# Low and high halves of the attention output made while the blocks are settled, and three row transfers a unit in place of six

## The edit

- exq and exk hold three rows for each content value (high half twice, low half once), so that a unit's key rows come in one transfer and each head's query rows in one: three transfers where six were. The projection stage stores each slot with three transfers of 256 KB instead of one of 512 KB. The maxima are taken over all KROW = 88 rows instead of 72.
- att is laid out by blocks of 256 tokens with the terms innermost, so that a turn's terms come in one transfer instead of four, now at step 6 of the turn instead of step 7. Adding is at step 7, the reciprocal at step 7; the division and the high half at step 1 of the next turn, the low half at step 2, the store of both halves at step 3. att_n holds both halves.
- The halves of Wo are made by GpSimd in the feed-forward before the attention and parked in DRAM (wo_s); in the drain both are loaded, with the settled halves of two groups, and TensorE does three of four parts of two groups' output products there (out_early).
- The last stage is in the same block as the attention; ScalarE and VectorE split nothing there. ScalarE's queue loads the residual rows.

```diff
...
 SC = float(HD + ROPE) ** -0.5
-HI_ROWS = ROPE + 2 * HD
-KROW = HI_ROWS + 4 * HD
+EX = 3 * HD
+KROW = ROPE + 2 * EX
...
-        exq = nc.dram_tensor("exq", (H, HD, 2, TOK), F32).ap()
-        exk = nc.dram_tensor("exk", (H, HD, 2, TOK), F32).ap()
-        att = nc.dram_tensor("att", (H, OR, TOK), F32).ap()
-        att_n = nc.dram_tensor("att_n", (H, HD, TOK), F32).ap()
+        exq = nc.dram_tensor("exq", (H, 3, HD, TOK), F32).ap()
+        exk = nc.dram_tensor("exk", (H, 3, HD, TOK), F32).ap()
+        att = nc.dram_tensor("att", (TC, H, HD, NTERM, TS), F32).ap()
+        att_n = nc.dram_tensor("att_n", (2, H * HD, TOK), F32).ap()
+        wo_s = nc.dram_tensor("wo_s", (2, P, DC * D), F32).ap()
...
-        VA = sbuf(set_b, "VA", [P, NT, H, VR], BF16)
+        VA = sbuf(set_b, "VA", [P, NT, H * HD, NV], BF16)
...
+                for c in range(DC):
+                    if c > 0:
+                        sp.wait_ge(wos["stored"], 32 * c)
+                    sp.dma_start(RAW[:, 0, 0:D], wo[:, D * c:D * (c + 1)]).then_inc(wos["loaded"], 16)
+                    sp.wait_ge(wos["split"], 2 * c + 2)
+                    sp.dma_start(wo_s[0, :, D * c:D * (c + 1)], wo_high[:, :].bitcast(F32)).then_inc(wos["stored"], 16)
+                    sp.dma_start(wo_s[1, :, D * c:D * (c + 1)], RAW[:, 1, 0:D]).then_inc(wos["stored"], 16)
...
+                for c in range(DC):
+                    pool.wait_ge(wos["loaded"], 16 * (c + 1))
+                    nc.gpsimd.tensor_scalar(wo_high[:, :], RAW[:, 0, 0:D], 1.0, 1.0, ALU.mult,
+                                            ALU.mult).then_inc(wos["split"], 1)
+                    pool.wait_ge(wos["split"], 2 * c + 1)
+                    nc.gpsimd.tensor_tensor(RAW[:, 1, 0:D].bitcast(F32R), RAW[:, 0, 0:D], wo_high[:, :],
+                                            ALU.subtract).then_inc(wos["split"], 1)
...
-                    sp.dma_start(ex[32 * c:32 * (c + 1), :, :, GW * g:GW * (g + 1)].rearrange("h d e t -> (h d) e t"),
-                                 b_ex[:, n % NSLOT, :, :].bitcast(F32)).then_inc(ex_stored[n % NSLOT], 16)
+                    part = ex[32 * c:32 * (c + 1), :, :, GW * g:GW * (g + 1)]
+                    for e, pair in ((0, halves_at(n)[0]), (1, 0), (2, 1)):
+                        sp.dma_start(part[:, e], b_ex[:, n % NSLOT, pair, :].bitcast(F32)).then_inc(ex_stored[n % NSLOT], 16)
...
-        o = dict((n, sem("o_" + n)) for n in ("terms_in", "recip", "sum", "total", "quotient", "settled", "wo_in",
...
-            raw = WOR[:, D * c:D * (c + 1)]
-            wh, wl = (rows_of(half(W, 0), c) for W in (WH, WL))
-            nc.vector.tensor_copy(wh, raw).then_inc(o["wo_high"], 1)
-            dve.wait_ge(o["wo_high"], c + 1)
-            nc.vector.tensor_tensor(wl, raw, wh, ALU.subtract).then_inc(o["wo_low"], 1)
...
+        o = dict((n, sem("o_" + n)) for n in ("terms_in", "recip", "sums", "quotients", "settled", "wo_in"))
+        ot_in = [sem(f"o_ot_in{g}") for g in range(G)]
+
+        def load_ot(sp, g, c0, c1, signal):
+            for e in range(2):
+                sp.dma_start(ot[g][e][:, c0:c1, :].bitcast(F32), att_n[e, P * c0:P * c1, GW * g:GW * (g + 1)].rearrange(
+                    "(c p) n -> p c n", p=P)).then_inc(signal, 16)
...
-            for h in range(4):
-                sp.dma_start(terms[32 * h:32 * (h + 1), :, :], att[bass.ds(i * 4 + (h - 4), 1)].rearrange(
-                    "h (e d) (c n) -> (h d c) e n", e=NTERM, c=TC)).then_inc(o["terms_in"], 16)
-
-        def store_quotient(sp, i):
-
-            sp.wait_ge(o["quotient"], i - 1)
-            sp.dma_start(att_n[bass.ds(i * 4 - 8, 4)].rearrange("h d (c n) -> (h d c) n", c=TC), terms[:, 0, :]
-                         ).then_inc(o["settled"], 16)
+            sp.dma_start(terms[:, :, :],
+                         att[:, bass.ds(i * 4 - 4, 4)].rearrange("c h d e n -> (h d) c (e n)")
+                         ).then_inc(o["terms_in"], 16)
...
+        def store_settled(sp, i):
+
+            sp.wait_ge(o["quotients"], i * 3 - 3)
+            sp.dma_start(att_n[:, bass.ds(i * 16 - 32, 16), :].rearrange("e q (c n) -> (q c) e n", c=TC),
+                         terms[:, 1:3, :]).then_inc(o["settled"], 16)
...
         def invert_terms(dve, i):
-            dve.wait_ge(o["terms_in"], i * 64 - 64)
+            dve.wait_ge(o["terms_in"], i * 16)
...
-        def add_terms(pool, i, n):
-            if n == 1:
-                pool.wait_ge(o["terms_in"], i * 64 - 64)
...
-            nc.gpsimd.tensor_tensor(terms[:, 0, :], terms[:, 0, :], terms[:, n, :],
-                                    ALU.add).then_inc(o["sum" if n == 1 else "total"], 1)
+        def add_terms(pool, i):
+            pool.wait_ge(o["terms_in"], i * 16)
+            nc.gpsimd.tensor_tensor(terms[:, 0, :], terms[:, 0, :], terms[:, 1, :], ALU.add).then_inc(o["sums"], 1)
+            pool.wait_ge(o["sums"], i * 2 - 1)
+            nc.gpsimd.tensor_tensor(terms[:, 0, :], terms[:, 0, :], terms[:, 2, :], ALU.add).then_inc(o["sums"], 1)
 
...
             nc.gpsimd.tensor_tensor(terms[:, 0, :], terms[:, 0, :], terms[:, NV, :],
-                                    ALU.mult).then_inc(o["quotient"], 1)
+                                    ALU.mult).then_inc(o["quotients"], 1)
+            pool.wait_ge(o["quotients"], i * 3 - 5)
+            pool.sem_inc(m["waited"], 1)
+            nc.gpsimd.tensor_scalar(terms[:, 1, :].bitcast(F32R), terms[:, 0, :], 1.0, 1.0, ALU.mult,
+                                    ALU.mult).then_inc(o["quotients"], 1)
+
+        def low_terms(pool, i):
+            pool.wait_ge(o["quotients"], i * 3 - 4)
+            nc.gpsimd.tensor_tensor(terms[:, 2, :].bitcast(F32R), terms[:, 0, :], terms[:, 1, :].bitcast(F32R),
+                                    ALU.subtract).then_inc(o["quotients"], 1)
...
-                sp.dma_start(K1[ROPE:HI_ROWS, cols].bitcast(F32),
-                             exk[heads, :, 1, cols].rearrange("h d t -> (h d) t")).then_inc(ex_in[tg], 16)
-                sp.dma_start(K1[HI_ROWS:KROW, cols].bitcast(F32),
-                             exk[heads, :, :, cols].rearrange("h d e t -> (h d e) t")).then_inc(ex_in[tg], 16)
+                sp.dma_start(K1[ROPE:KROW, cols].bitcast(F32), exk[heads, :, :, cols].rearrange("h e d t -> (h e d) t")
+                             ).then_inc(ex_in[tg], 16)
                 for h in range(2):
-                    a, b = ROPE + HD * h, HI_ROWS + 2 * HD * h
-                    head = bass.ds(pair * 2 + h, 1)
-                    sp.dma_start(X1[a:a + HD, tg, h, :].bitcast(F32),
-                                 exq[head, :, 0, cols].rearrange("h d t -> (h d) t")).then_inc(ex_in[tg], 16)
-                    sp.dma_start(X1[b:b + 2 * HD, tg, h, :].bitcast(F32),
-                                 exq[head, :, :, cols].rearrange("h d e t -> (h d e) t")).then_inc(ex_in[tg], 16)
+                    sp.dma_start(X1[ROPE + EX * h:ROPE + EX * (h + 1), tg, h, :].bitcast(F32),
+                                 exq[bass.ds(pair * 2 + h, 1), :, :, cols].rearrange("h e d t -> (h e d) t")
+                                 ).then_inc(ex_in[tg], 16)
...
-            if tail(i, k, 0):
+            if tail(i, k, 1):
                 sp.wait_ge(m["q_ps"], UNITS)
-                sp.dma_start(WOR[:, :], wo).then_inc(o["wo_in"], 16)
-            if tail(i, k, 2):
-                sp.wait_ge(m["vst"], UNITS)
-                for n in range(2 * AHEAD):
-                    load_num(sp, n)
-            if k == 6 and settled_turn(i):
-                store_quotient(sp, i)
...
+                for e in range(2):
+                    sp.dma_start(WO[e][:, :].bitcast(F32), wo_s[e]).then_inc(o["wo_in"], 16)
+                sp.wait_ge(o["settled"], 16 * (AHEAD * 32 // 4))
+                for g in range(2):
+                    load_ot(sp, g, 0, AHEAD, ot_in[g])
+            if k == 3 and from_turn(i, 2):
+                store_settled(sp, i)
+            if k == 6 and from_turn(i, 1):
...
-                    cols = att[bass.ds(p6 * 2 + h, 1), :, GW * t6:GW * (t6 + 2)].rearrange(
-                        "a r (g n) -> (a r) g n", g=2)
-                    sp.dma_start(cols[:, :, S * b:S * (b + 1)], OSB[32 * j:32 * j + OR, t6:t6 + 2, :]
-                                 ).then_inc(sums_out[t6 // 2], 16)
+                    parts = att[2 * t6 + b:2 * t6 + b + 3:2, bass.ds(p6 * 2 + h, 1)].rearrange("g a d e n -> (a d e) g n")
+                    sp.dma_start(parts, OSB[32 * j:32 * j + OR, t6:t6 + 2, :]).then_inc(sums_out[t6 // 2], 16)
 
...
-            if settled_turn(i):
-                if k in (1, 2):
-                    add_terms(pool, i, k)
-                elif k == 3:
-                    divide_terms(pool, i)
+            if k == 1 and from_turn(i, 2):
+                divide_terms(pool, i)
+            if k == 2 and from_turn(i, 2):
+                low_terms(pool, i)
+            if k == 7 and from_turn(i, 1):
+                add_terms(pool, i)
...
```

(167 more changed lines are left out.)

166 lines of the change are left out of this document (24 added, 142 removed).

## What the kernel has to compute

```python
# x: 8 x 256 x 512; N = LayerNorm over the last axis, eps 1e-5
x = x + 0.5 * ffn0(N(x))          # linear 512x512, bias, 16 low-rank updates
x = x + N(x) @ masked(W).T        # block mask 32x32
x = x + 0.5 * ffn0(N(x))
x = x + 0.5 * ffn1(N(x))          # silu(gate) * up, inner width 1376
x = x + attn(N(x))
x = x + 0.5 * ffn1(N(x))

def attn(x):                      # 128 heads, HEAD_DIM 4, ROPE 64, latent 64
    q_c = (x @ Wq_down @ Wq_up).reshape(b, s, 128, 4)
    k_c = (x @ Wkv_down @ Wk_up).reshape(b, s, 128, 4)
    v_c = (x @ Wkv_down @ Wv_up).reshape(b, s, 128, 4)
    q_r = (x @ Wq_rope).reshape(b, s, 128, 64)
    k_r = x @ Wk_rope             # one for all heads
    scores = (q_c . k_c + q_r . k_r) / sqrt(68)
    return (softmax(scores) @ v_c).reshape(b, s, 512) @ Wo
```

## Where the time went without the edit

| | |
|---|---|
| median of 3 runs | 2815.87 us (2815.36 to 2816.61) |
| the profiled execution | 2812.98 us, its span 2811.2 us |
| PE busy | 2700.0 us, 96% |
| DVE, ACT, POOL busy | 1654.4, 1620.5, 1528.9 us (59%, 58%, 54%) |
| DMA | 212.39 MB in 134,713 packets, 32,513 of them under 512 B |
| the chain that ended last | PE 54%, SPq (SyncE's DMA issues) 10%, issue 6%, DVE 4%, DMA 3% |

### Profiler output for the unedited kernel

One profiled execution on the slowest core, in us unless ns is written; L12 is line 12 of the kernel. 1 busy time (PEld: TensorE's weight loads), 2 busy tenths in 40 slices (PEclk: granted clock), 3 DMA queues, 4 the chain that ended last, 5 costly groups with the idle time before them and its releaser, 6 DMA issues.

```text
span 2811.2 us, 55337 instructions
## 1 busy us (share of the span) xinstructions
PE 2700.0 (96%) x16052; PEld 2113.2 (75%) x16052; DVE 1654.4 (59%) x2829; ACT 1620.5 (58%) x2000; POOL 1528.9 (54%) x1156
## 2 busy tenths in 40 slices
PE   7999999978999999999999999999999997999999
PEld 5878888856777777777777777777777775788887
DVE  7862222276777776777677677777777776422221
ACT  3331222165777777777777777777777776221221
POOL 2450000035777777777778777777777786620000
PEclk9999999989999999999999999999999998999999
DMA  3120000054333333333333333333333334500000
GB/s 131 56 63 13 15 15 15 1 210 131 81 88 88 88 84 84 93 83 84 91 84 84 94 79 88 91 83 85 91 83 87 89 88 112 181 29 15 15 15 15
DMA packets 134713, 212.39 MB, mean 76 GB/s; under 512 B 32513, under 2 KB 71425, under 8 KB 134146
## 3 DMA queue, kind: packets, MB, share of 16 engines
q1 hardware_dynamic: 134658, 211.68, 27.9%
HBM read 97.26 MB, written 46.14 MB: 51 GB/s over the span
## 4 chain that ended last, share of the span: by engine, by line
PE 54%; SPq 10%; issue 6%; DVE 4%; DMA 3%; ACT 2%; POOL 1%; DVEq 0%; ACTq 0%; POOLq 0%
PE psum L54 11%; PE psum L55 11%; PE psum L56 11%; PE psum L1210 8%; PE psum L1270 5%; PE psum L1269 5%; PE psum L1249 3%; SPq L1047 2%; SPq L1168 2%; DMA X<-exq 2%; SPq L1142 1%; DVE MXS L1310 1%; SPq L1137 1%; SPq L1144 1%; SPq L1135 1%
## 5 line engine op out<-in xcount | busy, mean ns | idle before, releaser
L1181 POOL TENSOR_TENSOR PL<-PB,PH 128x1024 f16<-128x1024 f32 x512 | 1087.6, 2144 | 385.5 <-ACT PH L1283 381.4
L1310 DVE TENSOR_REDUCE MXS<-psum 128x2 f32<-128x512 f32 x1024 | 654.6, 679 | 30.1 <-PE psum L1210 30.1
L1283 ACT CAST PH<-PB 128x1024 f16<-128x1024 f32 x512 | 535.8, 1046 | 46.9 <-ACT PB L1280 5.2
L1280 ACT ACTIVATE PB<-psum 128x1024 f32<-128x1024 f32 x512 | 523.0, 1022 | 7.5 <-POOL PL L1181 1.1
L1210 PE MATMUL psum<-K,X 72*128 72x256 f32 x2048 | 383.0, 307 | 27.6 <-DMA X<-exq 22.1
L54 PE MATMUL psum<-XAH,WRH 128*128 128x512 f32 x1024 | 405.5, 396 | 1.7 <-DVE VREST L773 1.4
L1270 PE MATMUL psum<-X,K 128*128 128x512 f32 x1024 | 406.7, 397 | 0.0
L55 PE MATMUL psum<-XAH,WRL 128*128 128x512 f32 x1024 | 405.8, 396 | 0.0
L1269 PE MATMUL psum<-X,K 89*128 89x512 f32 x1024 | 405.6, 396 | 0.0
L56 PE MATMUL psum<-XAL,WRH 128*128 128x512 f32 x1024 | 403.1, 394 | 0.0
L1210 PEld LDWEIGHTS psum<-K,X 72*128 72x128 f32 x2048 | 277.0, 189 | 132.8 <-issue 81.1
(11 more groups left out here) (134 smaller groups left out, 4275.0 us busy)
## 6 DMA issues: line engine op xcount, KB each, us to landing
X<-X SPq DMA_DIRECT2D x256, 256.0 KB, 2.9
RAW<-in_ffw SPq DMA_DIRECT2D x44, 384.0 KB, 3.1
WRAW<-in_wrope SPq DMA_DIRECT2D x64, 256.0 KB, 3.1
att<-OSB SPq DMA_DIRECT2D x512, 32.0 KB, 1.6
b_xn<-att SPq DMA_DIRECT2D x128, 128.0 KB, 2.4
exq<-X SPq DMA_DIRECT2D x16, 512.0 KB, 4.0
exk<-X SPq DMA_DIRECT2D x16, 512.0 KB, 3.7
K<-exk SPq DMA_DIRECT2D x256, 32.0 KB
```

What stands on the lines that cost most here:

```text
L1181: nc.gpsimd.tensor_tensor(PL[:, k % 2, half_at], PB[:, b, :], PH[:, k % 2, half_at], ALU.subtract).then_inc(m["p_low"], 1)
L1280: nc.scalar.activation(PB[:, b, :], ST[b], ACT.Exp, scale=SC).then_inc(m["exps"], 1)
L1283: nc.scalar.copy(PH[:, slot, 1024 * b:1024 * (b + 1)], PB[:, b, :]).then_inc(m["p_high"], 1)
L1310: nc.vector.tensor_reduce(MXS[:, (k - 1) % 2, 2 * j:2 * j + 2], MX[j % 2].rearrange("p (q n) -> p q n", q=2), AXX, ALU.max).then_inc(m["ma ...
```

## A guess before measuring

The prediction took TensorE to pace the loop, stopped each turn by SyncE's queue, with the drain and projection stage also deciding. 2815.9 us less 36 (loop) and 14 (drain), plus 12 (projection), gave 2778 us, range 2756 to 2803.

## Measured

Run time stayed within half a per cent, down by 0.3%.

The changed kernel takes 2806.89 us (median of 20 runs, 2803.56 to 2811.33) against 2815.99 us for the kernel before (20 runs, 2812.2 to 2818.44): a ratio of 0.997, 95% interval 0.9963 to 0.9976, or 9 us less where 38 us less were forecast. The time lies above the forecast range of 2756 to 2803 us. The profiled execution has a span of 2804.1 us where the one before has 2811.2 us.

A forecast was written before the change was run, and what follows sets the result against it.

The forecast's parts named there:

- The drain: 14 us less expected: After the last unit: weights and outputs already split, 24 of 64 output products moved into idle time, about 14 us less.
- The loop: 36 us expected: Attention loop: SyncE's queue no longer falls behind, so TensorE's stops and the refilling after them go, 36 us less.
- TensorE's waits for query rows: Attention loop: 28 waits at turn ends, because query rows land late through SyncE's queue; 22.1 us to be won.
- those for the row of maxima: Attention loop: 30 waits of TensorE, also ascribed to SyncE's queue at turn ends; 9.3 us to be won.
- refilling: Attention loop: time TensorE loses refilling after each stop, to be won with the waits; estimated at 5 us.
- The projection stage: 12 us expected: Projection stage before the loop: 8.4 MB of stores cost 22 us, about half hidden in gaps between bursts, plus 12 us.
- the splitting of the output weight: Feed-forward before the attention: GpSimd is idle there, so splitting the output weight costs nothing.
- The feared way to a slower kernel: Loop: GpSimd's settling delays low halves 1.5 us a turn, stores cost 22 us; about 2825 us; chance of slower 0.05.

## Review

### Why the prediction was wrong

**Main cause.** The two parts of the change free one and the same stop of the attention's loop, and each brings a cost outside it. The stop was SyncE's queue, which fell behind with its issues at the end of each turn (a turn is eight units, a unit two heads by two sequences), so that the rows of the next unit came late: it was 10% of the chain that ended last and is 1%. From the first to the last unit the changed kernel wins 26.4 us, and 19.3 us of them are given back: 16.6 us ahead of the first unit and 2.7 us in the drain, where a gain was expected. With the row transfers alone the kernel took 2792.1 us, 23 us less than before; with the settling and drain alone 2799.0 us, 16 us less; with both 2806.9 us, 9 us less. Had they added up it would be 39 us. By the stretches of the profiled executions, from the first to the last unit the three kernels are 29.9, 26.4 and 26.4 us shorter than before, while the time ahead of the first unit grows by 8.1, 8.1 and 16.6 us, and the last unit to the end changes by -0.4, +4.7 and +2.7 us. The gain comes once, but each part brings its own price.

**The drain: 14 us less expected, 2.7 us more measured; the step that failed outright.** The prediction took the 13.5 us without matmuls in 37 us, and the last link of 12.31 us of loading and splitting, as time to be had, and counted 24 of the 64 output products as moved into idle time. But the kernel before already did the same 24 products while it waited for its last heads to be settled, from 25.1 to 44.4 us after the transposition of the last unit's maxima, and took up the other 40 at once. In the changed kernel the 24 are done 33.5 us after it, the other 40 wait for the settled halves of the last heads, and TensorE stands still for 17.5 us, until 50.9 us. It then needs 28.3 us for the 40 where the kernel before needed 32.6 us, so 4.3 us of the 6.6 us come back, and the splitting that was taken away can have given no more than these. With no early products the changed kernel took 2818.5 us, 11.6 us more than with them, and its drain was 16 us longer than the one before, about the 16.8 us (an estimate, 24 at 0.7 us) of the 24 products.

What the prediction did not follow is the chain that settles the last heads: value products, store of the sums, load of the terms, reciprocal, products on GpSimd, store, load. From the end of the last value products to the landing of the settled store it took 16.2 us before and takes 22.7 us now. It is longer for transfers that the change puts next to it. 5 MB of weight and output halves are issued ahead of eight stores of sums, which then take 6 to 11 us to land where the median of all is 1.6 us. ScalarE's queue starts 4 MB of residual rows at 2370.49 us, 0.5 us ahead of the first of the last four stores; the last of these takes 5.05 us, and the load of the terms 8.14 us. With those 4 MB held back until the terms had landed, the two took 1.69 and 4.54 us, but the store of the settled halves 7.09 instead of 2.16 us, and the whole kernel 2804.9 us. With the early products behind the last value products it took 2805.0 us, because these then waited 7.9 us for a store of sums. Both are 2 us under the 2806.9 us of the changed kernel, with times that overlap; the transfers of the drain, 20.7 MB in 105 us where there were 17.1 MB, move against one another. The settled outputs count twice in them, as halves, where before a single copy was loaded and split on chip. No kernel had both moves, a single copy, or no preloaded halves, so how much of the 14 us could be had stays open.

The Trainium skill, "DMA: Bandwidth & Descriptors", section "Issuing engines are not separate DMA queues", says that DMAs started by different engines run on the same 16 DMA engines and interleave, and that another issuing engine saves only sequencer time. The trace agrees: ScalarE's queue, not used for these loads before, took 3.4 us from a store and 3.6 us from a load of SyncE's.

**The loop: 36 us expected, 26.4 us measured; one term not won, one left out.** The prediction took off TensorE's waits for query rows (22.1 us), those for the row of maxima (9.3 us) and 5 us of refilling. The first was right: these waits are gone, and a turn fell from 53.4 to 52.37 us, where eight times a unit's 6.46 us is 51.68. The refilling was somewhat more than 5 us: with the rows alone the first 248 units are 29.7 us shorter, 7.6 us more than the 22.1 us. The 9.3 us were no matter of SyncE's queue: with the rows alone they stayed at 9.3 us, with both at 6.7 us. They belong to VectorE's reciprocal, 1.74 us, which the change moves from one step to another but leaves in front of the negated maxima of a unit. With the reciprocal cut to 16 of its 256 columns the turn took 51.68 us and the kernel 2782.5 us, 24 us less than the changed kernel: the reciprocal costs more than the waits that it shows as. The term left out lies in the last eight units, which take 52.8 us where they took 50.4 us, and 50.1 us with the rows alone. The moved reciprocal stands there in front of the last maxima, TensorE waits 1.70 us, its granted clock is 0.56 over the next 6 us (mostly the lower level, 1.2 GHz), and the last unit comes 7.55 us after the one before it; with the short reciprocal the clock stays at 1.00 (2.4 GHz), it comes after 4.25 us, and the last eight units take 49.5 us.

**The projection stage: 12 us expected, 16.6 us measured ahead of the first unit; right in sign, the size put together from two prices of which one was missed.** The prediction took 22 us for 8.4 MB more stores and hid half of them. The stores come in bursts with the DMA engines near full (351 and 314 GB/s in the last 20 us, with TensorE busy 6.1 us of 10), and with the rows alone they cost 8.1 us ahead of the first unit, 6.8 us of it in the stage. The other price goes with the settling half: VA now holds the three parts of a value side by side, so ScalarE and GpSimd write every third bf16. ScalarE's 16 copies went from 605 to 1072 ns, 7.5 us in all, GpSimd's from 620 to 1061 ns. With the settling alone, where stores are as before, the copies take 1070 ns and the first unit is 8.1 us late, 4.7 us of it in the stage. That the layout of VA alone costs these 4.7 us is likely by the traces but not shown, as no run changed it alone. With both halves the stage is 14.6 us longer, and 13.2 to 14.7 us in the four other kernels that keep the changed stage, so together the two prices come to somewhat more than their sum of 11.5 us. The rest of the delay is older than the stage: it starts at 562.9 us before and between 564.2 and 567.3 us in all the other kernels, the rows alone (564.3) among them, in which no weight is split. So whether the splitting of the output weight costs nothing, as the prediction has it, stays open within some 3 us.

**GpSimd.** The feared way to a slower kernel, settling steps that hold up the low halves in every turn, didn't come about: the turn is 52.37 us with the new steps and 52.36 us with the old ones (rows alone). Only in the drain do they stand in the chain: the division and the high half keep two of the subtractions for the value products 1.3 us apart (2352.39 to 2353.67 us).

### What to carry to other kernels

When two changes attack the same wait, cost each alone: the wait can be won once, and the costs come with each. Before calling idle time in a drain free, follow the chain that ends it, and see what already runs behind it: moving work ahead of a chain wins nothing if that work was hidden behind the chain before. What counts is when the chain's last link lands and how much work is left then. Preloads and doubled copies are not free in a drain whose chain is made of small stores and loads: they queue ahead of the 32 KB that everything waits for.

### What the runs showed of the hardware

A cast from PSUM to bf16 on ScalarE, 128x512, takes 605 ns when four neighbours are written together and 1072 ns when every element stands 6 bytes from the next; VectorE's subtraction that reads the same layout went only from 681 to 691 ns. GpSimd's plain copy into that layout went from 620 to 1061 ns, its subtraction that reads and writes it only from 1281 to 1293 ns. The Trainium skill, "SBUF — State Buffer", section "Door 1: The DMA port swizzle (why `[64,N]` ≈ `[32,N]`)", says that steps are free as long as two accesses fall into a 16-byte line, up to 8 bf16. VectorE's reads here agree; ScalarE's writes with a step of 3 bf16 don't, and the measurement decides.

A 32 KB store that lands in 1.6 us at the median took 5.05 us when it was issued 3.2 us after another engine's queue had started 4 MB of loads, and 1.69 us without these loads. A reciprocal of 128x256 f32 took 1.74 us and one of 128x16 took 0.24 us, 6.3 ns a column between the two, against 0.69 us for a subtraction over 512 columns.
